# Weight clipping and rounding on GpSimd instead of VectorE, and one reciprocal issued earlier, in a two-block MetaFormer kernel

## The chip, the cores and the metric

The kernel runs on one core of a Trainium2 chip. The metric is the device time of one execution in microseconds (us). The core's engines are TensorE (PE in the profile, its weight loads PEld), VectorE (DVE), ScalarE (ACT), GpSimd (POOL) and SyncE (SP, which issues most of the DMAs). Each engine takes its instructions in program order; engines wait for one another through semaphores.

## The reference, cut to what matters

The network has two blocks on an image batch of 16 x 16 x 16 pixels with 192 channels (4096 tokens, in fp32). Block 0 is a mixture of convolutions and then a feed-forward network (FFN) with 4-bit quantisation; block 1 is attention with relative positions and then a mixture of experts (MoE). The change lies in how block 0 prepares the FFN's weights:

```
x = x + conv_mixture(ln_c(x))                      # gates from pooled channels, 4 bilinear scales
xq  = round(clip(ln_t(x) / mean(alpha_a1), -8, 7))
wq1 = round(clip(w1 / alpha_w1[:, None], -8, 7))   # w1 is 768 x 192
h   = clip(gelu(xq @ wq1.T * alpha_w1 * mean(alpha_a1) + b1), -10, 10)
hq  = round(clip(h / mean(alpha_a2), -8, 7))
wq2 = round(clip(w2 / alpha_w2[:, None], -8, 7))   # w2 is 192 x 768
x = x + (hq @ wq2.T * alpha_w2 * mean(alpha_a2) + b2)
```

`wq1` and `wq2` depend on the inputs alone, so they can be made at any time before the first matmul that reads them.

## The kernel before, in words

All 4096 tokens stay in SBUF as `x`, 32 tiles of 128 tokens, in 8 chunks of 4 tiles. The program is one instruction list for each engine, written out by hand; there is no planner. The order within an engine is the order of its lines.

The stages of block 0, with the lines of `kernel.py`:

- **Normalise and 1x1 convolution** (the first 31 us). For each chunk VectorE takes statistics, GpSimd makes scales, ScalarE normalises, TensorE transposes and multiplies. VectorE's loop also holds `alphas()` (the activation scales) and three steps of reciprocals of the weight scales: `inverse_alpha2()` and `inverse_alpha1(0)`, then behind the loop parts 1 and 2. `alpha1` has 768 columns on 96 partitions, in four parts of 192 (line 852). Each step adds one to the semaphore `al_inv`.
- **Gates.** VectorE waits for the pooled channels (`a_xc`), makes `spread` (line 893), TensorE makes one small product from it (line 1634), and VectorE makes the softmax over the two best experts from it in a row of small instructions (lines 897 to 936): `cmp`, `hmax`, `hexp`, `cnt`, `top`, `gate`, `gsel`, `gw`, `gsum`. Most of them have two inputs in SBUF. On TensorE the same product stands ahead of three quarters of the spatial weights (line 1612) and of 16 matmuls of zeros that keep the engine working (`keep_warm`, line 1619).
- **Effective kernels.** For each image group g (0, 1) and each part of the 25 taps (9, then 16) VectorE mixes the experts' kernels into `weff` (lines 944 and 947) and VectorE and ScalarE write four block-diagonal copies each into `wbd` (lines 951 and 1395). TensorE's `conv(g, part)` waits for that part (line 1650).
- **Convolution and conv2.** `conv2(b)` (lines 1666 and 1667) makes an image's output; VectorE adds it to `x` (line 1049) and takes FFN statistics, chunk by chunk. Eight images of the first group are done among the taps of the second; from image 8 on they need the second group's result.
- **FFN.** After image 9 TensorE transposes the first quantised chunk (`ffn_transposes(0, 0)`, line 1679), which waits for VectorE's `rounded(0)` and `clipped(0, 0)` (lines 965 and 972); then it waits for `wq_ready` and begins the hidden products.

The weights' way before the change: VectorE inverts the scales, GpSimd multiplies `w1s` (96 x 1536) and `w2s` (128 x 1152) by them (lines 670 and 671) when `al_inv` has reached 5, and VectorE clips and rounds both in `rounded_weights()` (lines 861 to 865), which stands in its chunk loop behind chunk 2. Part 3 of `alpha1` is inverted behind the last `wbd`, so `al_inv` reaches 5 there. GpSimd's list ahead of the two products ends with eight small steps on `bias_rows` (lines 615 to 625); behind them stand `ffn_norm(0)`, `output_bias()` (lines 630 to 644), `qkv_lows()` (line 650) and `ffn_norm(1)` to `ffn_norm(3)`. The semaphores `wq_prod`, `wq_round` and `wq_ready` order product, clip, round and use.

Of the kernel before, what the change touches and what calls it, by code (L numbers as in the profile page):

```python
# [5 lines left out]
ALU = mybir.AluOpType  # L6
# [50 lines left out]
MAGIC = 1.5 * 2.0 ** 23  # L57
QMIN, QMAX, HMAX = -8.0, 7.0, 10.0


def flat(ap):

    names = [f"a{i}" for i in range(len(ap.shape) - 1)]
    return ap.rearrange(f"p {' '.join(names)} -> p ({' '.join(names)})")
# [70 lines left out]
def build(nc, a, out, qk_rows):  # L135
    ctx = ExitStack()
    with ctx:
        def sb(name, shape, dt=F32):
            return ctx.enter_context(nc.sbuf_tensor(name, shape, dt))

        def sem(name):
            return ctx.enter_context(nc.semaphore(name))
# [42 lines left out]
        wq1 = sb("wq1", [HALF, 2, HID], BF16)  # L185
        wq2 = sb("wq2", [P, HT, C], BF16)
# [63 lines left out]
        w1s = early("w1s", [HALF, 2, HID])  # L250
        alpha1 = early("alpha1", [HALF, HID])
        w2s = early("w2s", [P, HT, C])
# [100 lines left out]
        al_inv, wq_prod, wq_round, wq_ready = sem("alpha_w_inverses"), sem("wq_scaled"), sem("wq_rounded"), sem("wq_ready")  # L353
# [211 lines left out]
        def _(gp):  # L565
# [86 lines left out]
            def ffn_norm(k):  # L652
# [17 lines left out]
            gp.tensor_tensor(w1s[:, :, :], w1s[:, :, :], alpha1[:, :].unsqueeze(1).broadcast_to([HALF, 2, HID]), ALU.mult)  # L670
            gp.tensor_tensor(w2s[:, :, :], w2s[:, :, :], alpha2[:, :].unsqueeze(1).broadcast_to([P, HT, C]),
                             ALU.mult).then_inc(wq_prod, 1)
            gp.wait_ge(act_inv, 1)
            gp.wait_ge(consts, 4)
            ffn_norm(0)
# [131 lines left out]
        def _(dve):  # L807
# [42 lines left out]
            def inverse_alpha1(part):  # L850
                cols = slice(part * HID // ALPHA_STEPS, (part + 1) * HID // ALPHA_STEPS)
                dve.reciprocal(alpha1[:, cols], alpha1[:, cols]).then_inc(al_inv, 1)
# [3 lines left out]
                dve.reciprocal(alpha2[:, :], alpha2[:, :]).then_inc(al_inv, 1)  # L856


            def rounded_weights():
                dve.wait_ge(wq_prod, 1)  # L860
                dve.tensor_scalar(w1s[:, :, :], w1s[:, :, :], QMIN, QMAX, ALU.max, ALU.min)
                dve.tensor_scalar(w2s[:, :, :], w2s[:, :, :], QMIN, QMAX, ALU.max, ALU.min).then_inc(wq_round, 1)
                dve.wait_ge(wq_round, 1)
                dve.tensor_scalar(wq1[:, :, :], w1s[:, :, :], MAGIC, MAGIC, ALU.add, ALU.subtract)
                dve.tensor_scalar(wq2[:, :, :], w2s[:, :, :], MAGIC, MAGIC, ALU.add, ALU.subtract).then_inc(wq_ready, 1)

            dve.memset(idle[:, :], 0.0).then_inc(idle_set, 1)
            LEAD = 4
            for n in range(LEAD):
# [15 lines left out]
                    inverse_alpha1(0)  # L885
            inverse_alpha1(1)
            inverse_alpha1(2)


            dve.wait_ge(a_xc, 2)  # L890
# [63 lines left out]
                    dve.wait_ge(g_wsum, 1)  # L954
                    dve.tensor_scalar(mixb[:, :], gsum[:, :], convl_b[:, 0:1], None, ALU.mult).then_inc(g_wsum, 1)

            inverse_alpha1(3)
            dve.wait_ge(w_hi, 1)
            dve.tensor_tensor(flat(relh[:, 1, :, :, :]), flat(relr[:, :, :, :]), flat(relh[:, 0, :, :, :]),
                              ALU.subtract).then_inc(w_lo, 1)  # L960
# [1 line left out]
            def rounded(n):  # L962

                dve.wait_ge(f_scaled, n + 1)
                dve.tensor_scalar(flat(xqb[:, :, :]), flat(xqf[:, :, :]), MAGIC, MAGIC, ALU.add,
                                  ALU.subtract).then_inc(f_round, 1)

            def clipped(n, u):

                past(dve, f_tp, n - 1)  # L970
                dve.wait_ge(f_round, n + 1)
                dve.tensor_scalar(flat(xq[:, u, :, :]), flat(xqb[:, :, :]), QMIN, QMAX, ALU.max, ALU.min).then_inc(f_xq, 1)
# [72 lines left out]
            for n in range(CHUNKS):  # L1045
                for b in range(2 * n, 2 * n + 2):
                    dve.wait_ge(c_out, b + 1)
                    xv = flat(x[:, 2 * b:2 * b + 2, :])
                    dve.tensor_tensor(xv, xv, out_ring[b % 3][:, 0:2 * C], ALU.add).then_inc(c_res, 1)
                dve.wait_ge(c_res, 2 * n + 2)  # L1050
                for t in range(CT):
                    last = dve.bn_stats(f_bn[:, n, t, :], x[:, n * CT + t, :])
                last.then_inc(f_stats, 1)
                dve.wait_ge(f_stats, n + 1)
                for t in range(CT):
                    last = dve.bn_aggr(f_mvs[:, n, t, :], f_bn[:, n, t, :])
                last.then_inc(f_mv, 1)
                if n == 2:
                    rounded_weights()
                if n == FFN_AT // 2 - 1:  # L1060
                    rounded(0)
                    clipped(0, 0)
                if n == 6:
                    rounded(1)
                    clipped(1, 1)
# [32 lines left out]
            def inputs(it, following, first=False):  # L1098
# [36 lines left out]
                for j in range(REL_UNIT, UNITS):  # L1135
                    d, m, half = (j - REL_UNIT) // 4, (j - REL_UNIT) // 2 % 2, j % 2
                    dve.wait_ge(i_hi, it * (UNITS - 4) + j - 3)
                    src, dst = rel_views(in_ring[IN_BANK[j]], rel[:, d, 1, m, :], d, half)
                    _, high = rel_views(in_ring[IN_BANK[j]], rel[:, d, 0, m, :], d, half)
                    dve.tensor_tensor(dst, src, high, ALU.subtract).then_inc(i_drained, 1)  # L1140
                    if not following:
                        first_maximum(j)
                    elif j in (REL_UNIT + 3, REL_UNIT + 4):
                        low_parts(n_hi, it * 2 + 4, 1, in_T[1], n_lo, j == REL_UNIT + 3, j == REL_UNIT + 4)
# [440 lines left out]
        def _(pe):  # L1585
# [186 lines left out]
            def maximum(b, third, o, h):  # L1772

                for batch, (_, _, first, _) in enumerate(BATCHES):
                    if h == first:
                        pe.wait_ge(operands[batch][o], (third + 1) * BATCH)
                if not (isinstance(b, int) and b == 0 and h < 2):
                    pe.wait_ge(m_drained, b * HEADS + h - 1 if h else b * HEADS - 1)
                for qt in range(2):
                    last = pe.matmul(m_ring[h % 2][:, qt * PX:(qt + 1) * PX], qa[0:QROWS, o, h, qt * P:(qt + 1) * P],  # L1780
                                     ka[0:QROWS, o, h, :], start=True, stop=True)
                last.then_inc(m_filled, 1)
# [333 lines left out]
```

## Time and profile before

| what | value |
|---|---|
| time, median of 3 runs | 732.42 us (731.65 to 736.4) |
| the profiled execution's own time | 730.8 us |
| its span in the profile | 729.0 us |
| busy, share of the span: PE / DVE / ACT / POOL | 93% / 70% / 62% / 43% |
| mean granted TensorE clock | 0.978 of full speed |
| chain that ended last, by engine | PE 62%, DVE 18%, issue 6%, ACT 6%, DMA 4%, POOL 2% |

How to read it: the busy shares are means over stages with different limits, so they say little about a change that touches the stretch from 28 to 90 us only. For that stretch one reads the chain of work that ended last, in order of time (each line is a piece on the path that sets the end), and beside it the timelines of the engines, which list instructions with their start, their duration, and in brackets the idle time ahead of them and what ended it. Instructions of one line that follow each other are merged ("x6"). A starting instruction can still wait: its duration then holds the wait.

### The profile page before, as it was taken

What the parts mean: (1) busy time and instruction counts of PE and PEld (TensorE: products, weight loads), DVE (VectorE), ACT (ScalarE), POOL (GpSimd) and SP (SyncE); (2) the same over time, 40 slices, a digit from 0 to 9 for tenths busy, and PEclk for the clock granted to TensorE, in tenths of its full rate; (3) what the DMA queues carried; (4) which work ended last, traced back from release to release, by engine and by line L of the source; (5) the groups of instructions that cost most, each with busy time, mean ns of one, the idle gap of its engine ahead of it and who ended that gap; (6) DMA issues with size and microseconds to landing.
All of it is one profiled execution on the core that took longest, in us unless ns stands there. A gap on an engine that the chain in (4) does not pass through costs nothing.

```text
span 729.0 us, 17428 instructions
## 1 busy us (share of the span) xinstructions
PE 676.8 (93%) x6083; PEld 440.9 (60%) x6083; DVE 507.6 (70%) x1254; ACT 450.0 (62%) x812; POOL 314.8 (43%) x420
## 2 busy tenths in 40 slices
PE   7998686698987999999999999999999999999997
PEld 4877354466676566666666556565555665666654
DVE  5888799988888788888888554555555555556443
ACT  5765799956763767677777754545454544454442
POOL 6528326663776334444331033433334343434332
PEclk9989799999999999999999999999999999999999
DMA  8600000026578444444442000000000000000000
GB/s 236 147 1 1 0 1 0 0 49 204 174 223 249 135 129 126 135 121 112 116 115 56 5 1 1 23 1 23 1 22 0 22 0 22 0 5 16 0 24 22
DMA packets 58250, 45.92 MB, mean 63 GB/s; under 512 B 6415, under 2 KB 50255, under 8 KB 58195
## 3 DMA queue, kind: packets, MB, share of 16 engines
q1 hardware_dynamic: 56380, 40.99, 19.7%
q0 software_dynamic: 1824, 4.33, 2.1%
q8 instruction: 27, 0.44, 0.2%
q14 instruction: 19, 0.16, 0.1%
HBM read 28.40 MB, written 15.73 MB: 61 GB/s over the span
## 4 chain that ended last, share of the span: by engine, by line
PE 62%; DVE 18%; issue 6%; ACT 6%; DMA 4%; POOL 2%; SPq 1%; DVEq 1%; ACTq 0%; POOLq 0%
PE S L1962 12%; PE Z L1994 9%; PE S L1994 7%; PE Z L1877 4%; PE T L1780 4%; DMA qa<-negm 4%; PE S L1753 3%; PE S L1865 3%; DVE mx L1077 2%; PE Z L1753 2%; PE S L1650 2%; PE S L1999 2%; PE S L1837 2%; PE S L1888 1%; POOL turned L718 1%
## 5 line engine op out<-in xcount | busy, mean ns | idle before, releaser
L794 POOL TENSOR_TENSOR hl<-hf,hh 128x512 f16<-128x512 f32 x96 | 111.0, 1157 | 197.7 <-ACT hh L1564 197.7
L1077 DVE TENSOR_REDUCE mx<-T 128x2 f32<-128x512 f32 x192 | 124.9, 688 | 23.7 <-PE T L1780 23.1
L1564 ACT ACTIVATE hh<-hf 128x512 f16<-128x512 f32 x96 | 60.5, 630 | 81.5 <-DVE hf L1280 81.5
L1962 PE MATMUL S<-wdown,hh 128*128 128x192 f16 x744 | 86.9, 246 | 0.0
L1527 ACT ACTIVATE prob<-S 128x512 f32<-128x512 f32 x128 | 72.4, 592 | 22.6 <-PE S L1865 21.3
L1994 PE MATMUL S<-T,wgu 128*128 128x512 f16 x336 | 79.4, 379 | 0.2
L1994 PE MATMUL Z<-T,wgu 128*128 128x512 f16 x336 | 79.6, 379 | 0.0
L1780 PE MATMUL T<-ka,qa 112*128 112x256 f16 x384 | 74.5, 275 | 2.9 <-DVE mx L1077 1.5
L1280 DVE TENSOR_TENSOR hf<-Z,sg 128x512 f32<-128x512 f32 x48 | 33.0, 687 | 53.2 <-ACT sg L1560 52.9
L1962 PEld LDWEIGHTS S<-wdown,hh 128*128 128x128 f16 x744 | 63.1, 98 | 8.4 <-issue 5.9
L1280 DVE TENSOR_TENSOR hf<-S,sg 128x512 f32<-128x512 f32 x48 | 33.1, 690 | 50.2 <-ACT sg L1560 50.2
L1560 ACT ACTIVATE sg<-Z 128x512 f32<-128x512 f32 x48 | 28.4, 592 | 52.0 <-PE Z L1994 44.9
L1865 PE MATMUL S<-qa,ka 124*128 124x256 f16 x256 | 49.6, 277 | 6.4 <-DMA qa<-negm 6.4
L1994 PEld LDWEIGHTS S<-T,wgu 128*128 128x128 f16 x336 | 32.0, 98 | 38.1 <-DVE hf L1280 3.4
L1994 PEld LDWEIGHTS Z<-T,wgu 128*128 128x128 f16 x336 | 30.4, 97 | 38.7 <-issue 8.9
L1271 DVE SCALAR_TENSOR_TENSOR x<-S,comb,x 128x192 f32 (+1 forms) x92 | 34.2, 413 | 26.5 <-PE S L1962 26.3
L1877 PE MATMUL Z<-prob,Vb 128*17 128x256 f32 x768 | 50.8, 382 | 0.3 <-ACT negm L1468 0.2
L1962 PE MATMUL S<-wdown,hl 128*128 128x192 f16 x372 | 51.0, 246 | 0.0
L1780 PEld LDWEIGHTS T<-ka,qa 112*128 112x128 f16 x384 | 34.9, 98 | 15.0 <-DVE mx L1077 6.1
L1688 PE MATMUL S<-xqT,wq 96*128 96x512 bf16 x96 | 27.2, 408 | 14.8 <-ACT xqT L1413 8.0
L1560 ACT ACTIVATE sg<-S 128x512 f32<-128x512 f32 x48 | 28.5, 594 | 19.9 <-PE S L2000 14.0
L1527 ACT ACTIVATE prob<-Z 128x512 f32<-128x512 f32 x64 | 37.8, 590 | 2.4 <-PE Z L1865 2.0
(287 smaller groups left out, 1442.6 us busy)
## 6 DMA issues: line engine op xcount, KB each, us to landing
qk_rows<-qk SPq DMA_DIRECT2D x12, 512.0 KB, 5.0
qk_rows<-rel SPq DMA_DIRECT2D x8, 512.0 KB, 3.7
qa<-qk_rows SPq DMA_DIRECT2D x32, 128.0 KB, 2.8
qa<-qk_rows SPq DMA_DIRECT2D x16, 256.0 KB, 3.5
x<-in_x SPq DMA_DIRECT2D x8, 384.0 KB, 5.5
out<-x SPq DMA_DIRECT2D x7, 384.0 KB, 2.6
qk_rows<-rel SPq DMA_DIRECT2D x8, 256.0 KB, 4.5
qa<-qk_rows SPq DMA_DIRECT2D x32, 64.0 KB, 2.7
```

The source lines that it names most:

```text
L794: gp.tensor_tensor(hl[:, e % 2, m, :], hf[:, m, :], hh[:, e % 2, m, :], ALU.subtract).then_inc(h_lo, 1)
L1077: dve.tensor_reduce(mx[:, o, :, h], m_ring[h % 2].rearrange("p (t k) -> p t k", t=2), AX.X, ALU.max).then_inc(m_drained, 1)
L1280: dve.tensor_tensor(hf[:, m, :], g_ring[j % 2][1], sg[:, j % 2, :], ALU.mult).then_inc(g_drained, 1)
L1527: act.activation(prob[:, i, :], s_ring[i % 3], ACT.Exp, scale=HD ** -0.5).then_inc(s_drained, 1)
L1560: act.activation(sg[:, j % 2, :], g_ring[j % 2][0], ACT.Silu).then_inc(g_silu, 1)
L1564: act.activation(hh[:, e % 2, m, :], hf[:, m, :], ACT.Copy).then_inc(h_hi, 1)
L1753: last = pe.matmul(dst, lhsT, rhs, start=(n == 0), stop=(n == len(parts) - 1))
L1780: last = pe.matmul(m_ring[h % 2][:, qt * PX:(qt + 1) * PX], qa[0:QROWS, o, h, qt * P:(qt + 1) * P], ka[0:QROWS, o, h, :], start=True, stop ...
L1865: last = pe.matmul(s_ring[h % 3][:, kt * PX:(kt + 1) * PX], ka[0:SROWS, o, h, kt * P:(kt + 1) * P], qa[0:SROWS, o, h, :], start=True, stop ...
L1877: last = pe.matmul(z_bank[h % 4 * 2 * HD:h % 4 * 2 * HD + HD + 1, 0:PX], Vb[:, o, kt, h, :], prob[:, h, kt * PX:(kt + 1) * PX], start=(kt ...
L1962: last = pe.matmul(d_bank[half][:, t * C:(t + 1) * C], h[:, e % 2, m, tok], wdown[:, w, e, m, :], start=(k == m == 0), stop=(k == 2 and m ...
L1994: last = pe.matmul(g_ring[j % 2][k], wgu[:, w, cols], t[:, u, :], start=(fresh and i == 0), stop=(not fresh and i == 3))
```

## The change

GpSimd gets the four clip and round instructions, right behind its two products; VectorE loses them from its chunk loop. The reciprocal of part 3 of `alpha1` moves, on VectorE, from behind the last `wbd` to behind parts 1 and 2, that is ahead of `spread` and the gates. No shape, type or count of instructions changes.

```diff
@@ GpSimd
             gp.tensor_tensor(w2s[:, :, :], w2s[:, :, :], alpha2[:, :].unsqueeze(1).broadcast_to([P, HT, C]),
                              ALU.mult).then_inc(wq_prod, 1)
+            gp.wait_ge(wq_prod, 1)
+            gp.tensor_scalar(w1s[:, :, :], w1s[:, :, :], QMIN, QMAX, ALU.max, ALU.min)
+            gp.tensor_scalar(w2s[:, :, :], w2s[:, :, :], QMIN, QMAX, ALU.max, ALU.min).then_inc(wq_round, 1)
+            gp.wait_ge(wq_round, 1)
+            gp.tensor_scalar(wq1[:, :, :], w1s[:, :, :], MAGIC, MAGIC, ALU.add, ALU.subtract)
+            gp.tensor_scalar(wq2[:, :, :], w2s[:, :, :], MAGIC, MAGIC, ALU.add, ALU.subtract).then_inc(wq_ready, 1)
             gp.wait_ge(act_inv, 1)
@@ VectorE, ahead of the gates
             inverse_alpha1(1)
             inverse_alpha1(2)
+            inverse_alpha1(3)
@@ VectorE, behind the last wbd
-            inverse_alpha1(3)
             dve.wait_ge(w_hi, 1)
@@ VectorE, chunk loop (rounded_weights() itself, with the same four instructions and two waits, is removed)
                 last.then_inc(f_mv, 1)
-                if n == 2:
-                    rounded_weights()
```

## Rows read from the trace of the kernel before

**Rows 1.** The chain that ended last, 0 to 160 us: start, us, what.
```profile
35.99 6.13 PE T L1619 x16
42.12 8.75 PE S L1650 x56
...
68.92 1.31 DVE xq L972
...
81.15 0.88 POOL f_tmp L658
```

**Rows 2.** VectorE's timeline, 25 to 130 us: start, us, instruction, [idle before, releaser].
```profile
28.70 2.55 DVE L852 RECIPROCAL alpha<-alpha 96x192 f32<-96x192 f32 x2
31.48 0.39 DVE L893 TENSOR_SCALAR spread<-maskH,pool 128x32 f32<-128x32 f32 x2 [0.23 <-ACT xc L1335]
...
32.71 0.95 DVE L905 TENSOR_TENSOR cmp<-hgate 128x48 f32<-128x48 f32 x6
...
34.42 0.20 DVE L915 TENSOR_SCALAR top<-cnt 128x64 f32<-128x64 f32 x1
...
38.45 1.17 DVE L951 TENSOR_SCALAR wbd<-weff,mask 128x144 f32<-128x144 f32 x4
...
51.86 0.56 DVE L1049 TENSOR_TENSOR x<-x,Z 128x384 f32<-128x384 f32 x1 [1.69 <-PE Z L1667]
...
62.06 0.98 DVE L861 TENSOR_SCALAR w1s<-w1s 96x1536 f32<-96x1536 f32 x1
...
65.00 0.89 DVE L865 TENSOR_SCALAR wq<-w2s 128x1152 bf16<-128x1152 f32 x1
65.81 1.00 DVE L1049 TENSOR_TENSOR x<-x,Z 128x384 f32<-128x384 f32 x2
...
73.10 0.55 DVE L1049 TENSOR_TENSOR x<-x,T 128x384 f32<-128x384 f32 x1
...
78.20 0.36 DVE L972 TENSOR_SCALAR xq<-xqb 128x768 bf16<-128x768 bf16 x1
```

**Rows 3.** GpSimd's timeline, 25 to 140 us, and one row of it at 158 us.
```profile
26.55 0.24 POOL L605 TENSOR_TENSOR maskH<-mask,H_w 128x32 f32<-128x32 f32 x1 [3.37 <-DMA convl_b<-in_convl_b]
...
32.54 0.54 POOL L625 TENSOR_TENSOR bias_rows<-bias_rest,bias_mid 1x192 bf16<-1x192 f32 x1
49.75 3.72 POOL L670 TENSOR_TENSOR w1s<-w1s,alpha 96x1536 f32<-96x1536 f32 x1 [16.67 <-issue]
53.43 2.64 POOL L671 TENSOR_TENSOR w2s<-w2s,alpha 128x1152 f32<-128x1152 f32 x1
...
62.29 0.95 POOL L634 CAST bias_hi<-b 128x192 bf16<-128x192 f32 x1
...
67.19 2.82 POOL L650 TENSOR_TENSOR wqkv<-stage,wqkv 128x576 f16<-128x576 f32 x2
...
158.16 1.86 POOL L718 COPY turned<-qk 128x512 f16<-128x512 f16 x1
```

**Rows 4.** Three VectorE lines alone: count, duration min/median/max in ns, first and last start.
```profile
L905 DVE TENSOR_TENSOR cmp<-hgate x6: 176/180/437, 32.7 to 33.5; 128x48 f32<-128x48 f32 x2, 128x32 f32<-128x32 f32 x2, 128x16 f32<-128x16 f32 x2
...
L1004 DVE TENSOR_TENSOR x<-x,ys x8: 951/952/1739, 95.7 to 157.3; 128x768 f32<-128x768 f32 x4, 128x768 f32 x4
...
L1189 DVE TENSOR_SCALAR xn<-x,mv,rstd x32: 370/376/1234, 407.6 to 667.6; 128x192 f32 x24, 128x192 f32<-128x192 f32 x8
```

**Rows 5.** TensorE's timeline, 22 to 100 us.
```profile
64.90 0.60 PE L1667 MATMUL Z<-w2blk,mixT 128*128 128x192 f32 x2
...
88.60 1.89 PE L1688 MATMUL S<-xqT,wq 96*128 96x512 bf16 x4 [3.55 <-ACT hid L1424]
```

**Rows 6.** Stretches of 2 us: busy of PE, PEld, DVE, ACT, POOL; granted clock; DMA.
```profile
90.00:92.00 2.00, 2.00 (x13) 1.64 (x12) 0.00 (x0) 2.00 (x3) 0.00 (x0) 0.50 0.00 0
92.00:94.00 2.00, 2.00 (x27) 1.96 (x25) 1.76 (x3) 2.00 (x4) 0.00 (x0) 0.91 0.00 0
```

**Rows 7.** GpSimd's groups by line and shape: count, busy us, mean ns.
```profile
L770 POOL CAST wgu<-late_stage 128x384 f16<-128x384 f32 x16 | 8.1, 507 | 0.0
...
L619 POOL CAST bias_mid<-bias_rest 128x192 bf16<-128x192 f32 x1 | 0.3, 342 | 0.1
```

More of the change, by code:

```diff
@@ L856, in inverse_alpha2 @@
                 dve.reciprocal(alpha2[:, :], alpha2[:, :]).then_inc(al_inv, 1)
[L859 to L865, printed above, removed]
             dve.memset(idle[:, :], 0.0).then_inc(idle_set, 1)
```

## The prediction

> **What bounds the kernel now.** I read the chain that ended last in order of time, then the timelines of VectorE, GpSimd and TensorE around the pieces that the change touches. Up to 42 us the path runs through TensorE: its 16 matmuls of zeros take it from 35.99 to 42.12, where `conv` begins [rows 1]. The gates on VectorE are beside it. `spread` starts at 31.48, and the first copies of `wbd` end at 38.45 + 1.17 = 39.62 [rows 2], 2.5 us before TensorE takes them: that is all the cover the gates have. From there TensorE's taps and conv2 are the path, then VectorE from about 60 us to GpSimd's last `ffn_norm` at 81.15 [rows 1]. On VectorE's part stand the four instructions that are taken away: from 62.06 to 65.89 [rows 2], 3.83 us. GpSimd has nothing to do between 33.08 and 49.75, since `al_inv` reaches 5 late [rows 3].
>
> **The moved reciprocal.** Two reciprocals of this shape take 2.55 us [rows 2], one 1.28. VectorE was idle 0.23 us ahead of `spread` [rows 2], so `spread` starts at 32.53 in place of 31.48, 1.05 later. There it meets GpSimd's last bias step, 32.54 to 33.08 [rows 3], and by what follows waits for most of it. I take 1.4 us for the gates (1.05 to 1.6 are the ends). TensorE's small product, the spatial weights and the zeros stand in line behind `spread`, so its own readiness for `conv` also moves 1.4, to 43.5. Where the reciprocal stood it no longer costs 1.28, but there VectorE waits 1.69 for conv2 next [rows 2]: nothing gained.
>
> **GpSimd's new place.** With `al_inv` at 5 by 33.8 at the latest its two products start at once behind the bias steps, at about 33.2. The load of the weights can't hold them: at 26.55 GpSimd already passed a wait for a later load of the same queue [rows 3]. The products take 3.72 and 2.64 [rows 3], to 39.5. No row shows clip or round on GpSimd. The nearest are its one-input casts: 342 ns for 192 columns and 507 for 384 [rows 7], 0.86 ns for each further column, so 1.50 us for 1536 columns and 1.17 for 1152; twice both are 5.3. The ends: what VectorE paid, 3.83 [rows 2], and the two-input products, twice 6.36 = 12.7 [rows 3]; I take 5.3, since a cast has the same one tensor to read. GpSimd then works from 33.2 to about 45.1, with 0.3 for waits and turns. `wq_ready` comes 20 us before its use, and `ffn_norm(0)`, queued behind, needs statistics that come only during conv2: the two new waits hold up nobody. No DMA moves, and SP's queue is not touched.
>
> By a page of the Trainium skill (GPSIMD Engine Reference, section 3.1, Elementwise — side-by-side cycle accounting) GpSimd's best loop takes about 1.8 cycles an element. At 1.2 GHz I estimate 2.3 and 1.7 us from it, 8.1 in all, and the sum below would come out 2.8 us higher.
>
> **What GpSimd's work does to the gates.** This decides. In this trace a VectorE instruction that starts while a long GpSimd instruction runs often waits for that one's end. `xq` at 68.92 took 1.31 us, where 0.36 is usual [rows 1, 2], and GpSimd's `wqkv` pair ran until 70.01 [rows 3]. L1004, with both inputs in SBUF, took 1739 ns at 157.3 in place of 952, beside GpSimd's copies [rows 3, 4]; L1189 takes up to 1234 ns in place of 376 [rows 4]. Of the gates themselves the first `cmp` took 437 in place of 180 [rows 4], started at 32.71 [rows 2], behind the bias step that ended at 33.08 [rows 3]. VectorE's adds with one input in PSUM don't wait: 0.56 at 51.86, beside the 3.72 us product, and 0.55 at 73.10 [rows 2, 3]. The pair of engines takes turns: GpSimd's cast at 62.29 took 0.95 in place of 0.34 among VectorE's four instructions [rows 2, 3, 7], though the next of those was queued, and its copy at 158.16 took 1.86 [rows 3], after L1004 had come in between two copies.
>
> Put this on the gates: `cmp`, `hexp`, `top`, `gate`, `gsel` and `weff` are such instructions, over fifteen of them, each 0.2 to 0.5 us, and they meet six GpSimd instructions in a row. Each of the six then costs VectorE a wait, and VectorE gets on by one or two instructions a time. The first `cmp` is ready at 34.1 and gets in at 36.9; when GpSimd is done, at 45.1, VectorE stands at about `top`, which started at 34.42 [rows 2]. The gates are 10.7 us late (9.3 if they have come four instructions further, 11.8 if three fewer), and the first `wbd` ends at 50.3.
>
> **The sum.** `conv` starts at 50.3 in place of 42.12: +8.2. TensorE has by then been idle from 43.5. After its idle time before 88.60 [rows 5] its granted clock was 0.50, that is 1.2 GHz, and rose to 2.4 GHz at the start of the stretch from 92 us [rows 6]: 3.7 us at half speed, 1.9 us of work lost. I add 1.9 (0 to 3.8). Later parts of `wbd` come in step, each with more cover than the first.
>
> Against this stands the removed rounding. The 3.83 us don't all come out: VectorE's next adds, at 65.81, need conv2 of images 6 and 7, whose last matmul ends at 64.90 + 0.60 = 65.50 [rows 5]; the add of the second could end 0.8 us sooner. Then `xq` waits 0.95 for GpSimd [rows 1, 2], and GpSimd's steps ahead of `wqkv`, no longer among VectorE's roundings, end some 1.8 us sooner, so most of that goes too. I take 1.6 (0.8 to 3.8). From `xq` on VectorE is the path, and the shift goes through to the end.
>
> +8.2 + 1.9 − 1.6 = +8.5 on the profiled execution's own 730.8 us (span 729.0, 1.8 around it): 739.3. It stands 1.6 under the median of the runs, so on 732.4 the forecast is **741 us**, and with the terms at their ends about 737 to 746.
>
> **Rivals.**
> - *The waits don't pile up* (the other side: not slower). The gates' instructions are only 16 to 256 columns wide; if they slip past GpSimd's long instructions, only the reciprocal is left: `conv` +1.4, rounding −1.6, 732; with all of the 3.83 out, 730. It decides at the gates' waits in sum: TensorE's readiness less theirs is 43.5 − (39.62 + 1.4) = 2.5, so under 2.5 us of waits nothing moves, and above it each us is one of `conv`. For it: VectorE's adds beside GpSimd's products cost no more than alone [rows 2]. Against it: the first `cmp` itself.
> - *VectorE keeps its turn.* If whoever is first keeps the other out and VectorE's queued instructions count as first, only the first product (2.8 us) and one or two gaps cost: `conv` +1.7 to +6, in all 733 to 737. Against it the cast at 62.29. The Trainium skill (SBUF — State Buffer, Who interferes with whom) says that issue order decides which of the two engines blocks, and that the block lasts the whole instruction; the trace agrees on the length (0.95 of waiting for the `wqkv` step), and on the order it shows turns.
> - *GpSimd's clip and round are dear*, at the price of its two-input products: 12.7 for 5.3, 741 + 7.4 = 748.
>
> **Chances.** Forecast 0.65 (737 to 746), dear clip and round 0.10 (746 to 750), kept turn 0.10 (733 to 737), no piling up 0.15 (730 to 733). One per cent of 732.4 is 7.3, about what a measurement can tell from no change: bounds 725.1 and 739.7. Of the forecast some seven tenths lie above 739.7, 0.46; with the dear case slower is 0.56. Faster would need more than the whole 3.83 twice over: 0.02. Within 1%: 0.42. The range takes in the forecast, the kept turn and half of each outer case: 731 to 748.
>
> **What would show it.** Right: GpSimd's products start at 33 to 34, the first `cmp` takes about 3 us and several of the gates' instructions one or two; TensorE idles before `conv`, which starts near 50 at a granted clock of 0.5; the clip and round rows are near 1.5 and 1.2. Wrong: the `cmp` and `top` rows keep their 0.2, `conv` starts before 45 us, or GpSimd's own rows stretch in place of VectorE's.

## The result: 2.8% slower, and more than twice as far from the time before as forecast

The changed kernel takes **752.12 us** (median of 6 runs, 751.68 to 753.56) against 732.03 us for the kernel before on the same chip (6 runs). The ratio is 1.0278, with a 95% interval of 1.0248 to 1.0308. The forecast was 741 us with a range of 731 to 748. The sign was right, the size was not: +20.1 us against +8.5.

The profiled execution has a time of its own of 751.99 us, a span of 750.2 and a mean granted clock of 0.960 (before: 730.8, 729.0 and 0.978). In the new file VectorE's lines from `spread` on stand one or two lower (`cmp` at 904), and ScalarE's and TensorE's four lower.

### Where GpSimd and VectorE spend 33 to 60 us

GpSimd's timeline of the changed kernel (start, us, instruction, idle time before and its releaser):

```profile
33.16 3.43 POOL L670 TENSOR_TENSOR w1s<-w1s,alpha 96x1536 f32<-96x1536 f32 x1 [0.60 <-POOL bias_rows L625]
36.56 2.60 POOL L671 TENSOR_TENSOR w2s<-w2s,alpha 128x1152 f32<-128x1152 f32 x1
39.26 5.40 POOL L674 TENSOR_SCALAR w1s<-w1s 96x1536 f32<-96x1536 f32 x1
44.72 4.11 POOL L675 TENSOR_SCALAR w2s<-w2s 128x1152 f32<-128x1152 f32 x1
48.91 5.40 POOL L677 TENSOR_SCALAR wq<-w1s 96x1536 bf16<-96x1536 f32 x1
54.29 4.09 POOL L678 TENSOR_SCALAR wq<-w2s 128x1152 bf16<-128x1152 f32 x1
...
79.74 0.20 POOL L658 TENSOR_TENSOR f_tmp<-f_mvs,eps 128x8 f32<-128x8 f32 x1 [21.36 <-DVE f_mvs L1054]
```

The two products start where the prediction put them and cost 6.0. Then the four clip and round instructions take 5.40, 4.11, 5.40 and 4.09, **19.0 us in all**. A one-input instruction with two operations is here dearer than a two-input product of the same shape (5.40 against 3.43). GpSimd is done at 58.4, not at 45.1; behind that it has 21 us to spare, so its own lateness costs nothing.

VectorE's timeline of the same stretch, and below it two of its lines alone (count, duration min/median/max in ns, first and last start):

```profile
32.95 0.28 DVE L892 TENSOR_SCALAR spread<-maskH,pool 128x32 f32<-128x32 f32 x2
...
34.08 9.45 DVE L904 TENSOR_TENSOR cmp<-hgate 128x48 f32<-128x48 f32 x6
...
44.81 3.75 DVE L917 TENSOR_TENSOR hexp<-hexp,top 128x64 f32<-128x64 f32 x1
...
49.14 3.94 DVE L923 TENSOR_TENSOR gate<-hexp,hinv 128x64 f32<-128x64 f32 x1
...
54.44 4.57 DVE L946 SCALAR_TENSOR_TENSOR weff<-weffe,gw,weff 128x144 f32<-128x144 f32 x3
59.04 1.17 DVE L950 TENSOR_SCALAR wbd<-weff,mask 128x144 f32<-128x144 f32 x4
```

```profile
L904 DVE TENSOR_TENSOR cmp<-hgate x6: 175/1388/4082, 34.1 to 43.3; 128x48 f32<-128x48 f32 x2, 128x32 f32<-128x32 f32 x2, 128x16 f32<-128x16 f32 x2
L904 DVE TENSOR_TENSOR cmp<-hgate x1: 2578/2578/2578, 34.1 to 34.1; 128x48 f32<-128x48 f32 x1
L904 DVE TENSOR_TENSOR cmp<-hgate x2: 175/1404/2632, 36.6 to 39.1; 128x32 f32<-128x32 f32 x1, 128x16 f32<-128x16 f32 x1
L946 DVE SCALAR_TENSOR_TENSOR weff<-weffe,gw,weff x1: 3760/3760/3760, 54.4 to 54.4; 128x144 f32<-128x144 f32 x1
```

Read the two timelines against each other. Six VectorE instructions are long: three of `cmp` (2.58, 2.63, 4.08), `hexp` (3.75), `gate` (3.94) and the first sum of `weff` (3.76). Undisturbed they take about 0.18, 0.18, 0.18, 0.23, 0.23 and 0.38. That is one wait for each of GpSimd's six instructions, 19.4 us in sum, and with the 1.5 of the reciprocal 20.9. The first copies of `wbd` end 20.6 late (60.21 against 39.62 [rows 2]); the small difference is a balance: the first `cmp` waited a quarter of a microsecond already before [rows 4], `top` and the first `weff` now wait 0.2 each, and VectorE no longer waits 0.25 for ScalarE ahead of `weff`. Each wait behind a product ends at the product's end (36.6 and 39.2). A wait behind a clip or round of `w1s` ends 1.2 to 1.3 us **earlier** than its row: the third `cmp` ends at 43.4, the row at 44.66; `gate` ends at 53.08, the row at 54.31. Behind those of `w2s` it ends only 0.2 to 0.3 earlier (`hexp` at 48.56 for 48.83, `weff` at 58.20 for 58.38). In the longer tail VectorE gets several instructions done before GpSimd's next one begins.

### The path to the end

The chain that ended last, and TensorE's timeline (both as above):

```profile
60.42 11.74 PE S L1646 x56
...
89.45 0.40 DVE xq L970
```

```profile
44.99 5.54 PE L1615 MATMUL T<-idle 128*128 128x512 bf16 x16 [7.21 <-ACT weffe L1343]
60.42 11.74 PE L1646 MATMUL S<-xc,wbd 128*128 128x256 f32 x56 [9.89 <-ACT wbd L1391]
...
108.23 1.89 PE L1684 MATMUL S<-xqT,wq 96*128 96x512 bf16 x4 [4.94 <-ACT hid L1420]
```

A stretch of the changed kernel (us; busy of PE, PEld, DVE, ACT, POOL with counts; granted clock; DMA):

```profile
60.00:64.00 4.00, 3.58 (x8) 2.83 (x9) 3.79 (x13) 2.07 (x6) 0.00 (x0) 0.50 0.00 0
```

`conv` starts at 60.42 against 42.12 [rows 1], +18.3. TensorE sat idle for 9.89 us before it, its granted clock in the stretch from 60 us is 0.50 (1.2 GHz), and the piece up to conv2 takes 11.74 against 8.75 [rows 1], +3.0. At `xq` 1.7 comes back: it ends at 89.85 against 70.23 [rows 1], +19.6, as 18.3 + 3.0 − 1.7. The first hidden layer is still 19.6 late (108.23 against 88.60 [rows 5]). The last 1.6 of the span's +21.2 come behind it. VectorE's lag on the kernel before is 20.47 at 116.13 us (the first add of the FFN's output to `x`), 21.05 at 151.34 (`hqa`), back at 20.71 at 178.02 (the last such add), and it ends at 21.2. TensorE's granted clock is lower there: 0.81 in the 16 us up to 123.63 and 0.89 in each of the next two stretches of 16 us, where the same work 19.63 us earlier has 0.86, 1.00 and 1.00. But over half of the 1.6 is there by 116 us, some is given back and lost again, and no run isolates the clock: what makes them stays open.

### The profile page after: what moved, and what is told of

It is laid out like the page before. It is cut to its first block, busy times and chain, and to the rows that moved or that the text cites. A ratio compares the mean times of both kernels' runs of the same rounds, so it can differ in the third digit from the quotient of the medians.

```text
span 750.2 us, 17428 instructions
## 1 busy us (share of the span) xinstructions
PE 683.7 (91%) x6083; PEld 447.7 (60%) x6083; DVE 522.4 (70%) x1250; ACT 450.1 (60%) x812; POOL 331.2 (44%) x424
## 4 chain that ended last, share of the span: by engine, by line
PE 62%; DVE 19%; issue 6%; ACT 5%; DMA 4%; POOL 1%; SPq 1%; DVEq 1%; ACTq 0%; POOLq 0%
PE S L1958 12%; PE Z L1990 8%; PE S L1990 7%; PE Z L1873 4%; PE T L1776 4%; PE S L1749 4%; DMA qa<-negm 3%; PE S L1861 3%; PE S L1646 2%; DVE mx L1073 2%; PE Z L1749 2%; PE S L1995 2%; PE S L1884 1%; PE Z L1861 1%; SPq L416 1%
## 5 line engine op out<-in xcount | busy, mean ns | idle before, releaser
L748 POOL TENSOR_TENSOR carry_g<-negone 128x1 f32<-128x1 f32 x16 | 3.0, 185 | 82.4 <-PE Z L1873 82.3
```

## The experiments

The theory on trial: GpSimd's instructions and VectorE's two-input instructions take turns, each GpSimd instruction costs the gates one wait of about its own length, and the loss is therefore GpSimd's time. Rivals were that the reciprocal or TensorE's clock makes the loss, that clip and round cost something other than waits, or that the number of turns counts and not their length.

### The change in steps

**The reciprocal alone.** Part 3 of `alpha1` early, as in the change; clip and round on VectorE as before; the products held until the gates are through. Against the kernel before:

```diff
             gp.wait_ge(al_inv, 1 + ALPHA_STEPS)
+            gp.wait_ge(w_lo, 1)
...
             inverse_alpha1(2)
+            inverse_alpha1(3)
...
-            inverse_alpha1(3)
             dve.wait_ge(w_hi, 1)
```

> The reciprocal of part 3 stands ahead of the gates, as in the changed kernel; GpSimd's products are held by one more wait until VectorE has made relh, so they start at 50 us as before, and clip and round stay on VectorE. Theory (each long GpSimd instruction costs one VectorE instruction of the gates a wait; GpSimd's clip and round are the bulk of the 20 us): spread 1.4 us later, conv 0 to 1.4 us later, 732 to 734. Rival (the reciprocal ahead of the gates is a good part of the loss, through the clock or a missed turn): over 736.

Measured: 734.44 us against 732.31, ratio 1.0031 [1.0001, 1.0061]. `conv` starts at 43.59, +1.6 on the 41.96 that TensorE's timeline of before shows for it.

**The products too.** The same without the wait on `w_lo`: the two products fall among the gates.

> As the kernel of the reciprocal alone, but GpSimd's two products start as soon as the scales are there (33 us); clip and round stay on VectorE behind chunk 2. Theory: two waits among the cmp rows of 2.4 and 2.5 us, first wbd +1.4 +4.9, less 2.5 of cover: conv 3 to 4 us later, 735 to 738. Rival (once GpSimd holds up the gates at all, most of the 20 us is gone, by the clock and what follows): over 742.

Measured: 736.72, ratio 1.0080 [1.0050, 1.0110]. `conv` starts at 46.40, 2.8 later than in the run before. VectorE's timeline, and TensorE's:

```profile
32.92 5.91 DVE L906 TENSOR_TENSOR cmp<-hgate 128x48 f32<-128x48 f32 x6
...
39.00 0.23 DVE L911 TENSOR_TENSOR hexp<-hgate,hmax 128x64 f32<-128x64 f32 x1
...
43.28 1.17 DVE L952 TENSOR_SCALAR wbd<-weff,mask 128x144 f32<-128x144 f32 x4
```

```profile
40.70 5.86 PE L1619 MATMUL T<-idle 128*128 128x512 bf16 x15 [2.70 <-ACT weffe L1347]
46.40 8.92 PE L1650 MATMUL S<-xc,wbd 128*128 128x256 f32 x56
```

Two GpSimd instructions, two waits, both inside `cmp`; from `hmax` on nothing waits. `cmp` takes 4.8 us more than in the run before, and TensorE sees 2.8, but not by `wbd`: VectorE's first copies end at 44.45 and ScalarE's at 44.61, well ahead of `conv`. ScalarE's exponential waits 7.41 us for VectorE's `hexp`, the evictions of the spatial weights stand behind it, TensorE's zeros wait for these, start at 40.70 (38.52 in the run before) and last up to `conv`. So the expected time came by another way than expected: here TensorE's own readiness sets `conv`.

**Clip and round on GpSimd, but late.** The reverse part: the reciprocal back behind the last `wbd`, so that all six GpSimd instructions fall behind the gates.

```diff
-            inverse_alpha1(3)
...
+            inverse_alpha1(3)
             dve.wait_ge(w_hi, 1)
```

> GpSimd clips and rounds as in the changed kernel, but the reciprocal stands in its old place behind the last wbd, so GpSimd's products start at 50 us and its clip and round run from 56 to 75. Theory: the gates run as before, conv starts near 42; the loss is elsewhere, since ffn_norm(0) stands behind the rounding on GpSimd: about 10 us, 741 to 745. Rival (the gates are not what matters, GpSimd's 19 us cost as much wherever they stand): 750 or over.

Measured: 746.00, ratio 1.0182 [1.0132, 1.0231], 1.0 above the expected range. `conv` starts at 41.82, as before the change, so the gates are free again. GpSimd's and VectorE's timelines:

```profile
55.67 5.40 POOL L674 TENSOR_SCALAR w1s<-w1s 96x1536 f32<-96x1536 f32 x1
...
65.33 5.40 POOL L677 TENSOR_SCALAR wq<-w1s 96x1536 bf16<-96x1536 f32 x1
...
74.78 0.20 POOL L658 TENSOR_TENSOR f_tmp<-f_mvs,eps 128x8 f32<-128x8 f32 x1
```

```profile
66.94 0.56 DVE L1047 TENSOR_TENSOR x<-x,Z 128x384 f32<-128x384 f32 x1 [1.61 <-PE Z L1663]
...
79.46 0.58 DVE L963 TENSOR_SCALAR xqb<-xqf 128x768 bf16<-128x768 f32 x1 [8.67 <-ACT xqf L1403]
```

The four durations (5.40, 4.12, 5.40, 4.10) are those of the changed kernel to 0.02 us, in quite other company. So they are the price of the instructions themselves and hold no wait for VectorE. VectorE's adds with one input in PSUM keep their 0.56 beside them. The loss has another way to the end here: `ffn_norm(0)`, behind the rounding on GpSimd, starts at 74.78, and VectorE waits 8.67 for what follows from it. So the price is paid at either place, among the gates (20.1 us) or ahead of `ffn_norm(0)` (13.7).

### What an instruction on GpSimd costs

**One operation in place of two, and a plain cast for the rounding.**

```diff
-            gp.tensor_scalar(w1s[:, :, :], w1s[:, :, :], QMIN, QMAX, ALU.max, ALU.min)
+            gp.tensor_scalar(w1s[:, :, :], w1s[:, :, :], QMIN, None, ALU.max)
...
-            gp.tensor_scalar(wq1[:, :, :], w1s[:, :, :], MAGIC, MAGIC, ALU.add, ALU.subtract)
+            gp.tensor_copy(wq1[:, :, :], w1s[:, :, :])
```

> The changed kernel, but each clip has one operation (the lower bound only) and each rounding is a plain cast, so that the weights are cast unrounded and not bounded above. Price by the number of operations: clips near 2.7 and 2.1 us, casts 1.5 and 1.2; waits in the gates about 10.5 us in all, conv near 52, 741 to 744. Price by the kind of instruction (a tensor_scalar on GpSimd costs 3.5 ns a column whatever it does): clips 5.4 and 4.1 again, conv near 55, 745 to 748. In both the time follows GpSimd's sum.

Measured: 742.88, ratio 1.0153 [1.0083, 1.0222]; `conv` starts at 51.73. GpSimd's timeline:

```profile
38.20 4.11 POOL L674 TENSOR_SCALAR w1s<-w1s 96x1536 f32<-96x1536 f32 x1
42.37 3.17 POOL L675 TENSOR_SCALAR w2s<-w2s 128x1152 f32<-128x1152 f32 x1
45.61 1.46 POOL L677 CAST wq<-w1s 96x1536 bf16<-96x1536 f32 x1
```

At 1536 columns: a cast 1.46, one operation 4.11, two operations 5.40. The second operation costs 1.3, the step from a cast to a first operation 2.65. The time lies in the range of the price by the number of operations, but the clip's 4.11 is neither of the two prices expected (2.7 and 5.4).

**Casts for all four.** This builds the price that the prediction assumed.

> The changed kernel with four plain copies and casts on GpSimd in place of clip and round (so the weights are used neither clipped nor rounded): the price that the prediction put on clip and round, 1.46 and 1.15 us a pair as the casts of the run with one operation measured. If the price of clip and round was the one failed step, the prediction's sum holds here: GpSimd done at about 45, conv near 48 to 51, 738 to 743. Rival (another step failed too, such as the clock or the tail): over 745, or under 735.

Measured: 738.63 against 731.24, ratio 1.0101 [1.0070, 1.0132]. GpSimd's and VectorE's timelines:

```profile
38.43 1.51 POOL L674 COPY w1s<-w1s 96x1536 f32<-96x1536 f32 x1
...
42.51 1.14 POOL L678 CAST wq<-w2s 128x1152 bf16<-128x1152 f32 x1
```

```profile
32.58 8.52 DVE L904 TENSOR_TENSOR cmp<-hgate 128x48 f32<-128x48 f32 x6
...
41.26 1.38 DVE L909 TENSOR_TENSOR hexp<-hgate,hmax 128x64 f32<-128x64 f32 x1
...
43.00 0.70 DVE L914 TENSOR_SCALAR top<-cnt 128x64 f32<-128x64 f32 x1
```

The casts take 1.51, 1.14, 1.46 and 1.14, 5.25 in all, where the prediction took 5.3, GpSimd is done at 43.65 and VectorE stands at `top` then, as the prediction's count of turns had it. The loss is 7.4 us against its +8.5. With the price it assumed, its sum comes out nearly, though not term by term: `conv` starts at 48.67 where it had 50.3, and the profiled span is 7.2 longer than before, for +8.5. Between this kernel and the changed one GpSimd's four instructions grow by 13.75 us and the time by 12.7 (losses of 7.4 and 20.1).

### What makes VectorE wait

**Eleven memsets** of 128 x 1792 on GpSimd among the gates, on a tile that is no longer needed; the two products behind the gates, clip and round on VectorE.

```diff
+            gp.wait_ge(a_conv1, CHUNKS)
+            for i in range(11):
+                gp.wait_ge(bias_steps, 7 + i)
+                gp.memset(c1w[:, :, :], 0.0).then_inc(bias_steps, 1)
+            gp.wait_ge(w_lo, 1)
```

> The kernel of the reciprocal alone, with 11 GpSimd memsets of 128 x 1792 (1.6 us each, over a tile that is dead by then) from 33 us on, in place of the products and roundings; the products follow at 51. These instructions write and do not read. Theory in its narrow form (a VectorE instruction with two SBUF inputs waits for GpSimd's reads): the cmp, hexp, gate and weff sums keep their times, only one-input instructions such as top and the first weff may wait, up to 1.6 each; conv at most 3 us later, 732 to 736. Rival (any long GpSimd instruction holds VectorE): as the copies, 746 to 750.

Measured: 742.42, ratio 1.0166 [1.0137, 1.0194], far above what I expected. VectorE's timeline beside GpSimd's 18.2 us of memsets (32.7 to 50.9):

```profile
33.30 0.72 DVE L911 TENSOR_TENSOR cmp<-hgate 128x48 f32<-128x48 f32 x6
...
34.78 1.22 DVE L921 TENSOR_SCALAR top<-cnt 128x64 f32<-128x64 f32 x1
...
39.37 1.18 DVE L953 SCALAR_TENSOR_TENSOR weff<-weffe,gw,weff 128x144 f32<-128x144 f32 x3
40.58 1.17 DVE L957 TENSOR_SCALAR wbd<-weff,mask 128x144 f32<-128x144 f32 x4
...
44.29 6.75 DVE L957 TENSOR_SCALAR wbd<-weff,mask 128x256 f32<-128x256 f32 x4
```

The two-input instructions (`cmp`, `weff` sums) don't wait at all for an instruction that only writes. Some with one tensor input do: `top`, and the second part of `wbd`, 128 x 256, which takes 6.75 for 1.14. TensorE then waits 4.54 for it, and from 52 to 60 us its granted clock is 0.50. I had overlooked that form; the nine-tap part of the same line, 128 x 144, is untouched. The Trainium skill (SBUF — State Buffer, Who interferes with whom) says that a VectorE instruction with two SBUF inputs contends with GpSimd instructions that read SBUF and not with ones that only write it, and that one-input forms contend when they run in a two-port mode. This run agrees with the part on writes (0.72 for the six `cmp`); the 6.75 for the four `wbd` fit the part on one-input forms, though no row shows the mode.

**Eleven copies** in the memsets' place, of the same tile onto itself: the same number and about the same length (19.1 us), but they read.

```diff
-                gp.memset(c1w[:, :, :], 0.0).then_inc(bias_steps, 1)
+                gp.tensor_copy(c1w[:, :, :], c1w[:, :, :]).then_inc(bias_steps, 1)
```

> As the kernel with memsets, but 11 GpSimd copies of the same 128 x 1792 tile onto itself (about 1.6 us each): read and write. Theory: eleven waits of about 1.4 us among the gates, first wbd some 16 us late, conv near 56 to 57, at a low clock, 746 to 750. Rival (it is the clip and round instructions or their tensors that hold VectorE, not GpSimd's work as such): conv before 46, 732 to 736.

Measured: 746.35, ratio 1.0220 [1.0191, 1.0249]; `conv` starts at 52.54. VectorE's timeline:

```profile
33.86 1.52 DVE L916 TENSOR_TENSOR hexp<-hgate,hmax 128x64 f32<-128x64 f32 x1
...
45.86 5.26 DVE L953 SCALAR_TENSOR_TENSOR weff<-weffe,gw,weff 128x144 f32<-128x144 f32 x3
```

Here the two-input instructions wait too: `hexp`, `gate`, two of `gsel` and the three sums take 1.2 to 1.8 each. (One-input `top` and the first `weff` take 1.34 and 1.44.) `conv` comes sooner than the 56 to 57 expected. The two runs' times, 742.42 and 746.35, hardly tell them apart; the rows of `cmp`, `hexp`, `gate` and `weff` do. So it is GpSimd's reading that holds two-input instructions.

**The same work in 42 pieces** of 192 columns (each product, clip and round cut into 8 or 6), everything else as in the change.

```diff
-            gp.tensor_scalar(w1s[:, :, :], w1s[:, :, :], QMIN, QMAX, ALU.max, ALU.min)
+            for t, cols in eighths:
+                gp.tensor_scalar(w1s[:, t, cols], w1s[:, t, cols], QMIN, QMAX, ALU.max, ALU.min)
...
```

> The changed kernel with each of GpSimd's six instructions cut into pieces of 192 columns (8 for w1s, 6 for w2s): the same work in 42 short instructions, somewhat longer in sum. Theory (turns: one wait for each VectorE instruction that needs the port, as long as one GpSimd instruction): some 18 to 20 instructions of the gates up to the first wbd each wait 0.4 to 0.8 us, first wbd some 10 us late, conv near 51 in place of 60, 741 to 746. Rival (VectorE's gates stand until GpSimd's whole stretch is over): conv at 60 or later, 752 or over.

Measured: 734.44 against 731.85, ratio 1.0043 [1.0011, 1.0076]: a loss of **2.6 us where the changed kernel loses 20.1**, and a clear miss of my expectation. GpSimd's and VectorE's timelines:

```profile
40.82 7.57 POOL L679 TENSOR_SCALAR w1s<-w1s 96x192 f32<-96x192 f32 x8
48.45 6.19 POOL L681 TENSOR_SCALAR w2s<-w2s 128x192 f32<-128x192 f32 x6
54.73 6.64 POOL L685 TENSOR_SCALAR wq<-w1s 96x192 bf16<-96x192 f32 x8
61.34 4.97 POOL L687 TENSOR_SCALAR wq<-w2s 128x192 bf16<-128x192 f32 x6
```

```profile
33.88 3.03 DVE L914 TENSOR_TENSOR cmp<-hgate 128x48 f32<-128x48 f32 x6
...
41.53 1.18 DVE L956 SCALAR_TENSOR_TENSOR weff<-weffe,gw,weff 128x144 f32<-128x144 f32 x3
...
44.20 1.52 DVE L956 SCALAR_TENSOR_TENSOR weff<-weffe,gw,weff 128x256 f32<-128x256 f32 x3
...
55.80 0.56 DVE L1057 TENSOR_TENSOR x<-x,Z 128x384 f32<-128x384 f32 x1 [1.86 <-PE Z L1673]
...
71.54 0.53 DVE L973 TENSOR_SCALAR xqb<-xqf 128x768 bf16<-128x768 f32 x1
```

GpSimd now works longer (25.4 us on clip and round against 19.0), yet up to the first `wbd` VectorE waits 3.7 us in all, against 19.4, and all of it beside the products' pieces (0.58 each): `cmp` loses 2.3, `hexp`, `gate` and `gsel` 1.4. Beside pieces of clip and round (0.86 to 0.98 in the mean) the first sums of `weff` take 1.18 and 1.52, what they take alone. VectorE doesn't win these turns at GpSimd's cost: a piece takes 0.85 to 0.90 beside those sums and 0.86 beside VectorE's adds from PSUM. So the theory needs a limit. A reading that fits is that a turn lasts while GpSimd's instruction reads, and that this is a small part of a short clip or round; no run shows it. The earlier release by 1.2 to 1.3 us in the changed kernel may be the same thing, though the 0.2 to 0.3 behind the rows of `w2s` doesn't follow from it.

The gain still isn't one over the kernel before: `conv` starts at 44.12, 2.2 later, and takes 9.97 for 8.92, so VectorE's first add comes at 55.80 against 51.86 [rows 2] and the first `xq` starts at 72.10 against 68.92 [rows 1]. `ffn_norm(0)`, from 66.28 on behind the rounding, is not what holds it: `xqb` starts without a wait. The run with the reciprocal alone has `conv` at 43.59, so most of what is lost by `conv` is lost there too.

### Repairs and the other term

**Pieces in another order.** The reciprocal late, the pieces behind the first `weff`, the rounding pieces between the `ffn_norm` steps, and `output_bias` behind them.

```diff
             ffn_norm(0)
-            output_bias()
-            qkv_lows()
+            in_pieces(wq1, w1s, rows1, *ROUND).then_inc(wq_ready, 1)
             ffn_norm(1)
+            in_pieces(wq2, w2s, rows2, *ROUND).then_inc(wq_ready, 1)
             ffn_norm(2)
             ffn_norm(3)
+            output_bias()
+            qkv_lows()
...
```

> GpSimd clips and rounds in pieces of 192 columns, the reciprocal stands in its old place, GpSimd's products begin only when VectorE has made the first weff, and ffn_norm(0) to ffn_norm(3) are put among the pieces, so that none waits for weights; output_bias and the qkv parts follow. Theory: the gates run as before, pieces of clip and round hold VectorE for next to nothing, products cost the second part of wbd up to 1 us; VectorE's 3.83 us of rounding go, of which 1.6 come out: 729 to 732. Rival (GpSimd's 31 us of pieces find no free place: ffn_norm or the first hidden product waits): 734 or over.

Measured: 737.23, ratio 1.0067 [1.0041, 1.0093], a miss. `conv` (41.13) and the first `xq` (67.75) are a little earlier than before, but TensorE's timeline shows a new wait:

```profile
91.43 4.02 PE L1699 MATMUL S<-xqT,wq 96*128 96x512 bf16 x9 [10.05 <-POOL b_rows L644]
```

`output_bias` ends at 91.07, and TensorE waits 10.05 us for its rows. What I moved back to make room was late next.

**More zeros.** The changed kernel with 58 matmuls of zeros (`WARM_GATES`) in place of 16, so that TensorE keeps working up to `conv`.

> The changed kernel with 58 matmuls of zeros ahead of conv in place of 16, so that TensorE is busy while it waits for the gates. Theory (conv's first 56 matmuls take 11.7 us in place of 8.9 since the clock has fallen to half in the idle time): conv starts at 60.4 as in the changed kernel and runs at full clock, 2.8 us less, 749 to 750. Rival (the half clock is hidden behind later parts of wbd): 752, no change.

Measured: 751.60, ratio 1.0281 [1.0254, 1.0308], the same as the changed kernel, so the expected gain didn't come. TensorE's timeline:

```profile
39.22 14.71 PE L1615 MATMUL T<-idle 128*128 128x512 bf16 x56 [1.43 <-ACT weffe L1343]
56.47 5.84 PE L1646 MATMUL S<-xc,wbd 128*128 128x256 f32 x18 [2.55 <-ACT wbd L1391]
```

It didn't test the clock cleanly. The zeros end at 53.9, 2.55 us short of `conv`, whose granted clock from 56 to 60 us is 0.67; and `conv` is itself earlier by 3.9. GpSimd's first product began a little later against the gates and the turns fell otherwise: five long waits in place of six, among them one-input `top` (2.19) and the first `weff` (3.84), and GpSimd's last instruction meets the 128 x 144 `wbd`, which doesn't wait. At the start of the first `xq` this run is 3.6 ahead of the changed kernel; that `xq` takes 1.31 for 0.40, beside GpSimd's `wqkv`. From 88 to 92 us the granted clock is 0.57 where the other's is 1.00, and by the second `xq` 1.2 is left. So a lead of 3.6 us ahead of the FFN can be lost again, 0.9 of it in that wait and the rest beside a lower clock, which no run isolates. What the half clock in `conv` alone costs at the end stays untested; that it can't be the main loss shows in the changed kernel itself, where 18.3 us are lost before `conv` begins.

**One clip in VectorE's gap.** The kernel before, with the clip of `w1s` alone moved up behind an add where VectorE waits for conv2.

> The kernel before, but VectorE clips w1s behind the add of image 4, where it waits 1.28 us for conv2, and does the other three instructions behind chunk 2 as before. Theory (VectorE's rounding costs only what stands behind conv2 of images 6 and 7): 0.8 us less on VectorE's path, 731 to 732, hard to tell from no change. Rival (the wait for image 5 is on the path): no change or slower.

Measured: 731.48 against 731.24, ratio 1.0003 [0.9970, 1.0037], no change, as expected. VectorE ends its roundings 0.8 us sooner, counted from `spread`, and then waits for GpSimd's `wqkv` step again (`xqb` 0.98 for 0.56, and `xq` 1.31 as before the move, with 0.36 usual [rows 2]). None of these versions beats the kernel before.

## Why the prediction was right or wrong

- **The step that failed: the price of clip and round on GpSimd.** The prediction took 5.3 us for the four, by the casts of [rows 7], with 3.83 and 12.7 as ends; they take 19.0. The ground given, that a cast too has one tensor to read, was the wrong likeness: by the inputs read a two-operation instruction is like a cast, by its price it is 3.6 times one. Even the dear rival, at the price of the two-input products, was too cheap, so the range missed as well. The 737 to 746 of "the terms at their ends" left out the price's own upper end of 12.7, which was put among the rivals at 0.10; its other ends add up to about 735 to 745. The Trainium skill (GPSIMD Engine Reference, section 3.1) gave 8.1 us by the estimate in the prediction; the rows say 5.40 us for 1536 columns, 4.2 cycles a column at the 1.2 GHz used there against its 1.8, and the rows decide. Put 19.0 into the prediction's own sum and it gives +22.2 against +21.2 in the span.
- **One wait for each GpSimd instruction: right.** The changed kernel shows six, the run with the products alone two, and the run with four casts six, with VectorE at `top` when GpSimd is done; the run with more zeros shows five, as the sixth meets an instruction that doesn't wait. Which instructions meet GpSimd's work was too coarse: VectorE was put at `top` when GpSimd is done, and stands at the sums of `weff`, since a clip lets it in before its row ends. That is why `conv` is +18.3, not the +21.9 that the sum gives at the true price. The run in pieces shows the rule's limit.
- **The reciprocal: right.** `spread` starts 1.5 later (1.4 taken), and alone it costs 2.1 us of the median.
- **TensorE's readiness at 43.5: wrong, without effect on the changed kernel's `conv`.** Its zeros start at 44.99 and end at 50.53. The evictions of the spatial weights stand on ScalarE behind the exponential, which waits 10.60 us for VectorE's `hexp`; I had counted only `spread`. `wbd` came last all the same. In the run with the products alone it is this term that sets `conv`, and in the run with four casts the zeros end at 48.84, level with `wbd` (48.53).
- **The clock: somewhat under.** +3.0 against 1.9, within the 0 to 3.8 given.
- **The removed rounding: right.** −1.7 against −1.6; `xq` takes 0.40 in place of 1.31 [rows 1], for GpSimd's `wqkv` no longer stands in its way.
- **Not foreseen:** another 1.6 us behind the first hidden layer, beside a lower granted clock and of open cause. The sum's agreement to 1 us at the true price is partly luck. It has `conv` 3.6 too late; against that stand 1.1 more at the lower clock and these 1.6.
- **The rivals.** That the waits don't pile up falls by 19.4 us of waits. A kept turn falls with the alternation: three instructions of VectorE's wait behind GpSimd's first three, in order. A wait as long as GpSimd's whole instruction holds for the products and the casts (within 0.1 us of the row's end), not for clip and round. Dear clip and round was the right case, at a price still 6 us too low.

## What to carry to other kernels

Price an instruction on GpSimd by a row with the same operations, not with the same number of inputs; where none exists, the range must reach past the dearest neighbour. Before moving work to an idle GpSimd, ask what VectorE does meanwhile: two-input SBUF instructions pay one wait for each long GpSimd instruction that reads, and so do some one-input ones (`top`, `weff`); adds from PSUM pay none. If the work has to go there, cut it into short pieces (here a loss of 2.6 us in place of 20.1, where the early reciprocal alone costs 2.1), and look next at what is queued behind it on GpSimd.

## What the runs showed of the hardware that I had not expected

- GpSimd at 96 x 1536 in fp32: copy or cast 1.5 us, one scalar operation 4.11, two-input product 3.43 (3.72 in the kernel before), two scalar operations 5.40; at 128 x 1152 in the same order 1.14, 3.17, 2.60 and 4.11.
- A clip or round that runs 5.40 us lets a waiting VectorE instruction in 1.2 to 1.3 us before its row ends, one of 4.1 us (128 x 1152) only 0.2 to 0.3; one of 192 columns (0.86 to 0.98) holds the first `weff` sums by nothing measurable. Why the hold shrinks faster than the columns is open.
- GpSimd memsets leave two-input instructions alone and hold some one-input ones: each 128 x 256 `wbd` takes up to 1.75 us in place of 0.35. Beside clip and round the one-input `weff` of 128 x 144 waits like a two-input one (3.84), the 128 x 144 `wbd` doesn't.
